# Scores of two pairs issued together behind the values of two pairs, in a flamingo layer with cross-attention and a mixture of experts

### Which function is being tuned?

```python
def layer(x, ctx, mask, g_xattn, g_ffn, ...):        # x (8, 256, 128), ctx (8, 1601, 128)
    x = x + tanh(g_xattn) * xattn(layernorm(x), ctx, ctx, mask, ...)
    x = x + tanh(g_ffn) * ffn(layernorm(x), ...)
def xattn(queries, keys, values, mask, ...):         # 16 heads of 64, 8 pairs of heads
    q, k, v = ((a @ W + b) for each)
    scores = q @ k.T / sqrt(64)
    scores = where(mask or causal (triu k=1), -1e30, scores)
    return softmax(scores) @ v @ Wo + bo
def ffn(x, ...):                                      # 8 experts, 512 hidden
    i = argmax(softmax(x @ Wr + br))
    return relu(xi @ W1[i] + b1[i]) @ W2[i] + b2[i], summed over experts with the rows of others zero
```

### What was edited?

In the six turns of the loop the work goes in four groups of two pairs. The scores of two pairs are made in one stretch right behind the values of two pairs, ahead of the output projection at the end of a batch; the second 128 query rows of the group's second pair go to free halves of the banks of q and of k and v. VectorE takes the maxima of these two first. The masked scores go straight to `prob`, and the buffer `masked` is dropped. VectorE evicts q of every second pair, which ScalarE did. The inputs' transposes move from the bank of q to that of the output projection. The projections run two pairs later against the scores, and the first and last batch are adapted at their joints.

```diff
+def a_pair(g):
+    return (2 * g + PAIRS - 2) % PAIRS
...
-        masked = sb("masked", [P, 2, W3])
...
+        ps_s2 = [ps_kv[:, 0:S], ps_q[:, S:2 * S]]
...
+            def loop_batch(b):
+                for g in range(PAIRS // 2):
+                    if g == 2:
+                        sum_context(b + 1)
+                    if g == 3:
+                        residual_of(b)
+                    for i in range(SUMS, SUMS + 2):
+                        for h in range(2):
+                            normalise(8 * b + 2 * g + i, h, (2 * (2 * g + i) + h) % SLOTS)
+                    if g == 3:
+                        scatter(b - 1)
...
-                s.activation(in_T[:, :], ps_q[:, :], ACT.Copy).then_inc(inT_ready, 1)
+                s.activation(in_T[:, :], ps_w[:, :], ACT.Copy).then_inc(inT_ready, 1)
...
-            def exponential(p, h, slot):
+            def exponential(p, h, slot, count=None):
                 head = 2 * p + h
-                act.wait_ge(max_ready, 2 * head + 2)
-                wait(act, probT_done, head + 1 - SLOTS)
+                act.wait_ge(max_ready, 2 * head + 2 if count is None else count)
                 for t, (lo, hi) in enumerate(((0, P), (P, W3))):
-                    s.activation(prob[:, slot, lo:hi], masked[:, slot % 2, lo:hi], ACT.Exp,
+                    s.activation(prob[:, slot, lo:hi], prob[:, slot, lo:hi], ACT.Exp,
                                  bias=neg_max[:, slot, t:t + 1], scale=-1.0,
                                  accum_out=row_sum[:, slot, t:t + 1]).then_inc(exp_done, 1)
+            def two_exponentials(p, j, which, heads=(0, 1)):
+                for h in heads:
+                    exponential(p + which, h, (2 * (j + which) + h) % SLOTS,
+                                4 * p + (7 + h if which else 4 + 2 * h))
...
+                    if last and j == 0:
+                        two_exponentials(8 * b + SUMS, SUMS, 0)
+                        two_exponentials(8 * b + SUMS, SUMS, 1, (0,))
+                        keep_q(8 * b + PAIRS - 2, PAIRS - 2)
+                        keep_kv(8 * b + PAIRS - 2, PAIRS - 2)
+                        two_exponentials(8 * b + SUMS, SUMS, 1, (1,))
+                    elif not (last and j >= PAIRS - AHEAD) and not (first and j == PAIRS - 1):
+                        if first and j == PAIRS - 2:
+                            keep_q(8 * (b + 1) + j - 2, j - 2)
+                            keep_kv(8 * (b + 1) + j - 2, j - 2)
                         for h in range(2):
...
+            def loop_batch(b):
+                for g in range(PAIRS // 2):
+                    j, p = 2 * g, 8 * b + 2 * g
+                    a = 8 * b + PAIRS - 2 + j
+                    if g == 0:
+                        context_now(b + 1)
+                    if g == 2:
+                        keep_y(b)
+                    if g == 0:
+                        two_exponentials(p + SUMS, j + SUMS, 0)
+                        two_exponentials(p + SUMS, j + SUMS, 1, (0,))
+                    keep_q(a, a_pair(g))
+                    keep_kv(a, a_pair(g))
+                    if g == 1:
+                        keep_mean(b)
+                    if g == 2:
+                        keep_x2T(b - 1)
+                    if g > 0:
+                        two_exponentials(p + SUMS, j + SUMS, 0)
+                    else:
+                        two_exponentials(p + SUMS, j + SUMS, 1, (1,))
+                    keep_kv(a + 1, a_pair(g) + 1)
+                    if g > 0:
+                        two_exponentials(p + SUMS, j + SUMS, 1)
+                    if g == 0:
+                        keep_inT(b + 1)
+                    for i in range(2):
+                        keep_oT(b, p + i, j + i, p + 2)
...
+            def masked_maximum(slot, t, scores):
+                lo, hi = ((0, P), (P, W3))[t]
+                v.tensor_tensor_reduce(out=prob[:, slot, lo:hi], in0=scores, in1=mask_now[:, lo:hi], scale=-SCALE,
+                                       scalar=FLOOR, op0=ALU.add, op1=ALU.min,
+                                       accum_out=neg_max[:, slot, t:t + 1]).then_inc(max_ready, 1)
             def maximum(p, h, slot):
                 head = 2 * p + h
                 dve.wait_ge(scores_done, p + 1)
-                wait(dve, exp_done, 2 * (head - 1))
+                wait(dve, probT_done, head + 1 - SLOTS)
                 settle(dve)
                 for t, (lo, hi) in enumerate(((0, P), (P, W3))):
-                    v.tensor_tensor_reduce(out=masked[:, slot % 2, lo:hi], in0=ps_s[slot % 2][:, lo:hi],
-                                           in1=mask_now[:, lo:hi], scale=-SCALE, scalar=FLOOR, op0=ALU.add,
-                                           op1=ALU.min, accum_out=neg_max[:, slot, t:t + 1]).then_inc(max_ready, 1)
+                    masked_maximum(slot, t, ps_s[slot % 2][:, lo:hi])
+            def shared_maxima(p, j):
+                dve.wait_ge(scores_done, p + 2)
+                dve.wait_ge(probT_done, 2 * (p + 2) - SLOTS)
+                settle(dve)
+                for h in (1, 0):
+                    masked_maximum((2 * j + 2 + h) % SLOTS, 1, ps_s2[h])
+            def own_maxima(j, h):
+                for t, (lo, hi) in enumerate(((0, P), (P, W3))):
+                    masked_maximum((2 * j + h) % SLOTS, t, ps_s[h][:, lo:hi])
+            def short_maxima(j):
+                for h in range(2):
+                    masked_maximum((2 * j + 2 + h) % SLOTS, 0, ps_s[h][:, W3:W3 + P])
...
+            def keep_q(p, j):
+                dve.wait_ge(q_done, p + 1)
+                v.tensor_scalar(q_T[:, j, :], ps_q[:, 0:S], bias_T[:, j:j + 1], None, ALU.add).then_inc(q_dve, 1)
...
+            def loop_batch(b):
+                for g in range(PAIRS // 2):
+                    j, p = 2 * g, 8 * b + 2 * g
+                    shared_maxima(p + SUMS, j + SUMS)
+                    if g > 0:
+                        for h in range(2):
+                            keep_probT(p, h, (2 * j + h) % SLOTS)
+                    for h in range(2):
+                        own_maxima(j + SUMS, h)
+                    short_maxima(j + SUMS)
+                    if g == 0:
+                        normalise_x(b + 1)
+                        for h in range(2):
+                            keep_probT(p, h, (2 * j + h) % SLOTS)
+                    if g == 3:
+                        for step in (3, 4, 5):
+                            choose(b - 1, step)
+                    for h in range(2):
+                        keep_probT(p + 1, h, (2 * j + 2 + h) % SLOTS)
+                    keep_q(8 * b + PAIRS - 1 + j, a_pair(g) + 1)
+                    if g == 3:
+                        for step in range(4):
+                            place(b - 1, step)
+                    fix_sums(p + SUMS, 2 * (j + SUMS) % SLOTS)
+                    invert_sums(p + SUMS, 2 * (j + SUMS) % SLOTS)
+                    for step in ((0, 1, 2, 3, 4, 5), (6, 7, 8, 9, 10, 11), (), ())[g]:
+                        second_norm(b - 1, step)
+                    if g == 2:
+                        for step in range(3):
+                            choose(b - 1, step)
+                        dve.wait_ge(max_ready, 4 * 8 * (b + 1))
+                        mask_of(b + 1)
+                    if g == 3:
+                        sum_context(b + 1)
+                    fix_sums(p + AHEAD, 2 * (j + AHEAD) % SLOTS)
+                    invert_sums(p + AHEAD, 2 * (j + AHEAD) % SLOTS)
...
-                all_q_kept(b - 1)
+                if isinstance(b, int) and b == 1:
+                    all_q_kept(0)
+                else:
+                    pe.wait_ge(x2_ready, 2 * (b - 1))
...
-                    t_.transpose(ps_q[:, t * P:(t + 1) * P], x_norm[:, t, :], ident[:, :])
+                    t_.transpose(ps_w[:, t * P:(t + 1) * P], x_norm[:, t, :], ident[:, :])
                 for t in range(QT):
-                    last = t_.transpose(ps_q[:, S + t * P:S + (t + 1) * P], ctx_now[:, t, :], ident[:, :])
+                    last = t_.transpose(ps_w[:, S + t * P:S + (t + 1) * P], ctx_now[:, t, :], ident[:, :])
...
+                pe.wait_ge(q_dve if j % 2 else q_act, PAIRS // 2 * (b - 1) + j // 2 + 1)
...
+            def score(out_, j, h, t):
+                mine = slice(h * DK, (h + 1) * DK)
+                return mm(out_, q_T[mine, j, t * P:(t + 1) * P], k_T[mine, j, 0:(t + 1) * P])
+            def two_scores(p, j, b, nb, nj):
+                pe.wait_ge(k_kept, p + 2)
+                for i in range(2):
+                    q_kept(b, j + i)
+                pe.wait_ge(max_ready, 4 * p)
+                for i, lo in ((0, 0), (1, W3)):
+                    for h in range(2):
+                        score(ps_s[h][:, lo:lo + P], j + i, h, 0)
+                for h in range(2):
+                    score(ps_s[h][:, P:W3], j, h, 1)
+                pe.wait_ge(k_kept, p + 4)
+                pe.wait_ge(v_kept, p + 4)
+                q_kept(nb, nj)
```

(111 more changed lines are left out.)

### Where does the old version spend its time?

One profiled execution on the slowest core, in us unless ns is written; L12 is line 12 of the kernel. 1 busy time (PEld: TensorE's weight loads), 2 busy tenths in 40 slices (PEclk: granted clock), 3 DMA queues, 4 the chain that ended last, 5 costly groups with the idle time before them and its releaser, 6 DMA issues.

```text
span 362.0 us, 11160 instructions
## 1 busy us (share of the span) xinstructions
PE 345.7 (96%) x2835; PEld 284.4 (79%) x2835; DVE 270.7 (75%) x1262; ACT 255.2 (71%) x936; POOL 190.5 (53%) x369
## 2 busy tenths in 40 slices
PE   7999999999999999999999999999999897989993
PEld 5866778787877887878787877787788666979993
DVE  4679995878687868786878687868785686876771
ACT  2686765888588768876878587858784766745762
POOL 7146455366536643674377447744672552255644
PEclk9999999999999999999999999999999999998998
DMA  6998202000400030004000400040003914233320
GB/s 206 258 371 229 93 2 91 4 2 1 122 0 0 0 120 0 0 0 120 0 0 0 120 0 0 0 134 0 0 10 155 404 62 131 62 102 91 113 65 13
DMA packets 21562, 27.87 MB, mean 77 GB/s; under 512 B 3649, under 2 KB 16789, under 8 KB 21536
## 3 DMA queue, kind: packets, MB, share of 16 engines
q1 hardware_dynamic: 19776, 23.85, 21.3%
q0 software_dynamic: 1504, 3.16, 2.5%
q10 hardware_dynamic: 256, 0.56, 0.4%
HBM read 19.00 MB, written 9.01 MB: 77 GB/s over the span
## 4 chain that ended last, share of the span: by engine, by line
PE 80%; DVE 9%; issue 3%; ACT 3%; DMA 2%; DVEq 1%; POOLq 0%; SPq 0%; POOL 0%; ACTq 0%
PE ps_kv L1255 16%; PE ps_o L1255 14%; PE ps_s L1255 13%; PE ps_t L1359 11%; PE ps_w L1255 10%; PE ps_q L1255 8%; PE ps_t L1255 7%; DVE masked L823 2%; DVE prob_T L842 2%; ACT prob L565 2%; DMA nat<-in_ctx 1%; PE ps_w L1396 1%; PE ps_s L1479 1%; DVE row_fix L830 1%; DMA sorted_rows<-rows,slot_i 1%
## 5 line engine op out<-in xcount | busy, mean ns | idle before, releaser
L433 POOL TENSOR_SCALAR prob<-prob,row_inv 128x128 f32<-128x128 f32 (+1 forms) x256 | 104.3, 427 | 126.1 <-DVE row_inv L836 125.8
L565 ACT ACTIVATE prob<-masked,neg_max 128x128 f32<-128x128 f32 (+1 forms) x256 | 113.3, 444 | 65.5 <-DVE neg_max L823 65.2
L823 DVE CUSTOM_DVE_ANT_0 masked<-ps_s,mask_now 128x128 f32<-128x128 f32 (+1 forms) x256 | 77.8, 353 | 44.9 <-PE ps_s L1255 41.5
L842 DVE COPY prob_T<-ps_t 128x384 f32<-128x384 f32 x123 | 64.9, 548 | 0.8 <-PE ps_t L1359 0.7
L1255 PE MATMUL ps_s<-k_T,q_T 64*128 64x128 f32 (+1 forms) x512 | 59.3, 350 | 1.5 <-DVE neg_max L823 1.5
L1359 PEld LDWEIGHTS ps_t<-ident,prob 128*128 128x128 f32 x384 | 41.0, 141 | 21.5 <-issue 17.3
L1359 PE MATMUL ps_t<-ident,prob 128*128 128x128 f32 x384 | 56.1, 282 | 0.6 <-DVE prob_T L842 0.5
L1255 PE MATMUL ps_o<-prob_T,v_nat 128*64 128x256 f32 (+1 forms) x512 | 49.8, 333 | 2.1 <-DVE prob_T L842 1.5
L565 ACT ACTIVATION_READ_ACCUMULATOR prob<-masked,neg_max 128x1 f32 x256 | 48.1, 188 | 0.0
L1255 PEld LDWEIGHTS ps_o<-prob_T,v_nat 128*64 128x64 f32 x512 | 31.7, 136 | 16.3 <-issue 2.1
L1255 PEld LDWEIGHTS ps_s<-k_T,q_T 64*128 64x128 f32 x512 | 33.6, 186 | 9.6 <-issue 6.7
(11 more groups left out here) (200 smaller groups left out, 543.7 us busy)
## 6 DMA issues: line engine op xcount, KB each, us to landing
ctx_buf<-in_ctx SPq DMA_DIRECT2D x8, 768.0 KB
sorted_rows<-pad_rows SPq DMA_DIRECT2D x8, 642.5 KB, 4.4
tile_in<-sorted_rows SPq DMA_DIRECT2D x24, 128.5 KB, 2.0
packs<-in_L_ffn_W SPq DMA_DIRECT2D x1, 2048.0 KB
packs<-in_L_ffn_W SPq DMA_DIRECT2D x8, 256.0 KB
nat<-in_ctx SPq DMA_DIRECT2D x8, 128.0 KB, 3.6
nat<-in_x SPq DMA_DIRECT2D x1, 768.0 KB, 6.2
w_in<-in_L_xattn_Wk SPq DMA_DIRECT2D x2, 256.0 KB, 4.4
```

The source lines that it names most:

```text
L433: g.tensor_scalar(prob[:, slot, lo:hi], prob[:, slot, lo:hi], row_inv[:, slot, t:t + 1], 1.0, ALU.mult, ALU.mult).then_inc(prob_ready, 1)
L565: s.activation(prob[:, slot, lo:hi], masked[:, slot % 2, lo:hi], ACT.Exp, bias=neg_max[:, slot, t:t + 1], scale=-1.0, accum_out=row_sum[:, ...
L823: v.tensor_tensor_reduce(out=masked[:, slot % 2, lo:hi], in0=ps_s[slot % 2][:, lo:hi], in1=mask_now[:, lo:hi], scale=-SCALE, scalar=FLOOR, ...
L842: v.tensor_copy(prob_T[:, slot % TSLOTS, :], ps_t[slot % 2][:, 0:W3]).then_inc(probT_kept, 1)
```

### How long did it take before?

| | |
|---|---|
| time before, median of 3 | 361.38 us (361.27 to 361.83) |
| the profiled execution: its own time, its span | 363.74 us, 362.0 us |
| granted TensorE clock, mean | 0.991 |
| PE busy | 345.7 us, 96% |
| weight load (PEld) busy | 284.4 us, 79% |
| DVE busy | 270.7 us, 75% |
| ACT busy | 255.2 us, 71% |
| POOL busy | 190.5 us, 53% |
| chain that ended last, PE's share | 80% |

### What happened to the run time?

The edit hardly moved the run time (+0.42%).

The changed kernel takes 362.79 us against 361.55 us of the kernel before, measured beside it in 26 runs each; the ratio is 1.0042, with a 95% interval of 1.0029 to 1.0056. It is slower by 1.0 to 2.0 us, where 5 us less were forecast.

A forecast was written before the change was run, and what follows sets the result against it. TensorE was taken to bound the loop. From 361.4 us, 9 us came off for fewer half/whole-array changes and 4 us were added for holds by other engines: about 356.5 us, between 352.3 and 360.6.

The forecast's parts named there:

- TensorE bounds the loop: In one loop turn of 35.30 us TensorE is busy for all 35.30, VectorE for 27.25 and ScalarE for 27.05.
- an exit and an entry: Around a run of half-array scores: entering from whole-array work costs 0.11 us, leaving 0.20; four runs lose both, 1.24 us.
- the gain at 1.4 us a turn: TensorE's saving in the loop: 1.24 us at scores plus some 0.2 at the output projection; 8.6 us over six turns.
- two edges: Both ends of the output projection, 3.76 us against 3.44 for its columns: 0.32 us, about one edge, some 0.2, saved.
- other engines would hold TensorE for 0.7 us a turn: Short holds of 0.1 to 0.2 us in most groups, about 4 us in all, estimated from VectorE and ScalarE load.
- more beside the mask and the routing: Holds of TensorE there would exceed the 0.1 to 0.2 us of most groups; included in 0.7 us a turn.
- The way to the other side: Bank and exponential chains hold TensorE over 0.4 us in each of 24 groups, giving 363 us; chance of slower 0.14.
- the chain: Each group's last exponentials end before VectorE sums, clears banks and lets q through; over 0.4 us a group if it holds.

### Why was the prediction wrong?

**The main cause.** TensorE stands still once in every turn of the loop (one turn handles one batch), ahead of the small matmuls that give the tokens of the previous batch their ranks within their experts, because VectorE delivers the choice of experts late. The wait is 1.02 us in the row, and 1.2 us by the distance from the transposes to the ranks (1.84 us, against 0.65 without it). Over six turns that is 7 us of standing. With the last steps of the choice moved to the group before and nothing else, the kernel took 358.1 us, 0.990 of the time before, and a turn fell from 35.8 to 34.9 us. With only the ranks moved behind the next projection it took 360.3 us, 0.992 of the time before, and a turn 35.0 us. The change as made stands at 1.004.

**That TensorE bounds the loop, and that fewer changes between half-array and whole-array work shorten its stream: right, and shown.** The prediction put an exit and an entry at 0.31 us and the gain at 1.4 us a turn. A tiny product put into the scores, so that TensorE goes once more from halves to whole and back, cost 0.28 us more than the same product put into whole-array work (turns of 36.45 and 35.34 us, four groups each). The Trainium skill says on its page "TensorEngine Tiling (Array Packing)", under Key Properties, that changing the tiling mode, not just the tile, drains TensorE; the runs agree that such a change costs time, 0.28 us for the pair, but no row shows the drain as such. Two parts of the gain came out otherwise. The output projection was to lose 0.2 us of "two edges" worth 0.32; it takes 3.68 us and took 3.76, a gain of 0.08, though only whole-array work now follows it, so most of the 0.32 was no edge. And six of the eight runs of transposes in a turn no longer stand behind scores and take 0.65 us where they took 0.71 when nothing holds what follows: 0.36 us a turn that the prediction did not count.

**That other engines would hold TensorE for 0.7 us a turn: this is the step that failed.** The time lost to holds, worked out as the turn measured (35.8) less the turn of before with the forecast gain taken off (35.5 - 1.4 = 34.1), is 1.7 us a turn, and 2.1 us if the gain at the transposes is counted too. The excess of 1.0 us, six times, is the 6 us between the forecast of 356.5 and the 362.8 measured. The estimate came from the load of VectorE and ScalarE, some 80%, for which it left VectorE's work at 27.25 us though the change moves evictions of q to it; measured are 29.9 us, 84% of the turn. Even so load was not the trouble: with the choice moved to where VectorE had been idle for 0.62 us, it did the same work in a shorter turn, 86% busy, and held nothing up at the ranks. What mattered was how far apart in its fixed order one result and its inputs stood, and how early TensorE asked for it. The diff showed both: the last three steps of the choice behind eight maxima, and the ranks ahead of a projection. The prediction spoke of "more beside the mask and the routing" and did not follow that one result.

**The way to the other side** was given as holds of over 0.4 us in each of 24 groups, with 363 us. The size was right, 1.7 us in four groups, but not the mechanism or the place, so that it came near the measured time is luck. More than half stands at one point, the ranks: 1.2 us a turn by the distance, 0.94 us by what moving the choice gave back. When the sums behind the last exponentials were moved behind the maxima that free the banks, the kernel got slower, 372.8 us, because the choice then came later still; that run therefore does not price the chain. The wait for the maxima does exist: with the choice early, 0.25 us stands ahead of one q projection in a turn. As the run with the early choice has about 0.8 us a turn of holds left (34.9 less 34.1), of which 0.4 us is a wait for the inputs' transposes, the chain can account for the smaller part only.

**What is left open.** The 0.4 us from the transposes to the first q projection of a turn (1.04 us, against 0.65), where TensorE waits for the inputs' transposes to be evicted, was not tried. Nor was it tried how much of the sum of the holds is left once the choice and the ranks are both mended.

### What carries over to other kernels?

When work is regrouped so that an engine gets its input in bursts, follow each single result that another engine asks for, from the last input to the wait, through the fixed order of both engines; an average load of 80% did not tell it here, nor did one of 86% bring the hold back. Small side work (here six operations on 16 columns, most of them 0.2 us) costs most where the bound engine waits for it ahead of work that does not need it: move the producer ahead into an idle gap, or the wait behind the next independent work. The price of a change between half-array and whole-array matmuls is best measured with one tiny product, put once inside and once outside the stretch: waits elsewhere take up part of what it adds, and the difference of the two is free of that only where they take up the same in both, as here.

### What did the runs show of the hardware?

An exit from half-array matmuls to the whole array and back cost 0.28 us together at the full granted clock. A stop of TensorE of 1.02 us in each turn left the granted clock at 1.00 in all turns. With stops of 1.62 us, in the kernel that took 372.8 us, it stayed at 1.00 in three of five turns and fell in two, right behind the stop, to 0.67 and 0.53 in two stretches of about 2 us each in the first of them, so that the turn went from 36.60 to 38.20 us. There the lost clock cost 1.6 us on top, as much again as the stop itself. Only these two stops of different length were seen, and the runs do not show what sets one turn apart from another.
